# The mixer's first weight tiles are turned and split in attention's last head, and three blocks become one

## The edit

It does these things. The last unit of the output projection gets its own buffer for loading (the one that K and V weights used), and the unit before the last but one is split into a part of the context's buffers, so the three last units no longer share one. The buffers of later stages lie over those of attention that the last head no longer reads. During the last head SyncE loads the tiles for dt, B and C, two x and two gate tiles and the vectors; VectorE turns the dt, B and C tiles between its groups of probabilities, ScalarE and GpSimd split them, and the layer norm of batch 0 and the turn and split of the first x tile follow in the same block. The layer norm of batch 1 and the mixer head become the start of the mixer block. There, TensorE goes from the three head projections to those of the first x and the first gate tile, and the second x tile is projected ahead of the first scan. The convolution of B and C has the mixer's form (three instructions over both batches, none for padding) in place of eight, six of them chained. The rest of the mixer's steps and the mixture of experts are as before.

```diff
--- before.py
+++ after.py
...
     HEADS = BATCH * KVH
     PAIRS_OF_HEADS = HEADS // 2
@@ -157,6 +94,7 @@
     FILLS = SB // 2
     UNITS = 2 * KVH
...
@@ -201,8 +140,10 @@
         return (a.v_hi if hi else a.v_lo)[:, 4 * n:4 * n + 4, :].rearrange("p i d -> p (i d)")
 
     def wo_split(u, hi):
-        if u == 2 * HEADS - 1:
+        if u == LAST:
             return (a.wv_hi if hi else a.wv_lo)[:, :, :, :].rearrange("p k j d -> p (k j d)")
+        if u == LAST - 2:
+            return a.ctx_hi[:, 2, DM:2 * DM] if hi else a.ctx_lo[:, 1, DM:2 * DM]
         return (a.w_hi if hi else a.w_lo)[:, :]
 
     def values(i, n, hi):
...
                 load_wo(2 * after)
                 load_wk(after + 2)
                 load_wo(2 * after + 1)
+                if after == HEADS - 2:
+                    sp.wait_ge(wk_lo, HEADS)
+                    sp.wait_ge(wv_lo, HEADS)
+                    sp.dma_start(a.kv_nat[:, :, :, :].rearrange("p w k d -> p (w k d)"), Wo[(UNITS - 1) * P:UNITS * P, :]).then_inc(last_loaded, 16)
+            sp.wait_ge(k_filled, CH * HEADS)
+            for w in range(3):
+                load_head_tile(sp, m, in_proj, w)
+            mixer_load_rows(sp, m, in_proj, 0, 0, 0)
+            sp.wait_ge(scores_filled, 2 * CH * HEADS)
+            load_vectors(sp)
+            sp.wait_ge(m.head_turned, 1)
+            mixer_load_rows(sp, m, in_proj, 1, 0, 1)
+            sp.wait_ge(m.head_turned, 2)
+            mixer_load_rows(sp, m, in_proj, 0, 1, 0)
+            sp.wait_ge(m.head_turned, 3)
+            mixer_load_rows(sp, m, in_proj, 1, 1, 1)
 
...
 
             def split_wo(u):
-                if u < 2 * HEADS:
+                if u == LAST:
+                    pool.wait_ge(last_hi, 1)
+                    pool.tensor_tensor(wo_split(u, False), a.kv_nat[:, :, :, :].rearrange("p w k d -> p (w k d)"),
+                                       wo_split(u, True).bitcast(F32), ALU.subtract).then_inc(last_lo, 1)
+                elif u < LAST:
                     pool.wait_ge(wo_hi, u + 1)
...
                 split_wo(2 * second + 1)
                 split_wk(after + 1)
                 split_wo(2 * after)
+            for w in range(3):
+                n = KD * m.head_count[w]
+                s, at = m.head_to[w]
+                pool.wait_ge(m.head_hi, w + 1)
+                pool.tensor_tensor(m.w_lo[:, s, at, 0:n], m.head_wt[w][:, 0:n], m.w_hi[:, s, at, 0:n].bitcast(F32),
+                                   ALU.subtract).then_inc(m.head_lo, 1)
+            pool.wait_ge(m.hi_x, 1)
+            pool.tensor_tensor(m.w_lo[:, 0, 0, :], m.wt[:, 0, :], m.w_hi[:, 0, 0, :].bitcast(F32), ALU.subtract).then_inc(m.lo_x, 1)
...
-                if u < 2 * HEADS:
+                if u < LAST:
                     act.wait_ge(wo_loaded, 16 * u + 16)
                     if u == 0:
                         act.wait_ge(q_filled, UNITS)
-                    elif u < 2 * HEADS - 1:
+                    elif u == LAST - 2:
+                        act.wait_ge(k_filled, CH * HEADS)
+                    elif u == LAST - 1:
+                        act.wait_ge(out_filled, u - 1)
+                    else:
                         act.wait_ge(out_filled, u)
...
                 hi_q(second)
-                hi_p(first, range(2, GR), after == KVH)
+                if after < HEADS:
+                    hi_p(first, range(2, GR), after == KVH)
+                else:
+                    hi_p(first, range(2, 5))
+                    hi_wo(LAST - 2)
+                    hi_p(first, range(5, GR))
                 hi_ot(first)
                 hi_wk(after)
                 hi_wv(after)
+                if after == HEADS:
+                    act.wait_ge(last_loaded, 16)
+                    act.wait_ge(v_filled, FILLS * PAIRS_OF_HEADS)
+                    act.activation(wo_split(LAST, True), a.kv_nat[:, :, :, :].rearrange("p w k d -> p (w k d)"), ACT.Copy).then_inc(last_hi, 1)
                 softmax(second, 0)
-                hi_wo(2 * first + 1)
+                hi_wo(2 * first + 1 if after < HEADS else LAST - 1)
                 softmax(second, 1)
                 if after == KVH:
                     for i in range(EARLY_TURNS - 2, SB - 2):
...
                 if after < HEADS:
+                    hi_q(after)
+                    hi_p(second, range(2, 4))
+                    hi_wv(after + 1)
+                    hi_p(second, range(4, GR))
+                    hi_wo(2 * second)
+                    hi_ot(second)
+                    if after == KVH:
+                        hi_k(after)
                     v_steps(p + 1)
-                else:
-                    hi_wo(2 * second + 1)
+
+            def hi_head(w):
+                n = KD * m.head_count[w]
+                s, at = m.head_to[w]
+                act.wait_ge(m.head_turned, w + 1)
+                if w == 0:
+                    act.wait_ge(out_filled, LAST - 1)
+                act.activation(m.w_hi[:, s, at, 0:n], m.head_wt[w][:, 0:n], ACT.Copy).then_inc(m.head_hi, 1)
+
+            last = HEADS - 1
+            act.wait_ge(m.ln_var, 1)
+            act.activation(t.std[:, 0:1], t.meanvar[:, 0, 1:2], ACT.Sqrt, bias=t.eps[:, 0:1]).then_inc(m.ln_std, 1)
+            hi_p(last, range(2))
+            hi_head(0)
+            hi_p(last, range(2, 4))
+            hi_head(1)
+            hi_p(last, range(4, 6))
+            hi_head(2)
+            hi_p(last, range(6, GR))
+            hi_ot(last)
+            for g in range(2):
+                act.wait_ge(m.ln_turned, g + 1)
+                act.activation(t.xn_hi[:, 4 * g:4 * g + 4, 0:SEQ], A[g][:, :].rearrange("p (k s) -> p k s", k=4),
+                               ACT.Copy).then_inc(m.ln_hi, 1)
+            act.wait_ge(m.turned_x, 1)
+            act.activation(m.w_hi[:, 0, 0, :], m.wt[:, 0, :], ACT.Copy).then_inc(m.hi_x, 1)
 
...
                             ready_mask(1)
                         if f == 5 and after == KVH:
                             add_out(0)
-                else:
-                    lo_ot(second)
-                    add_out(1)
+
+            def head_rows(w):
+                s, at = m.head_slot[w]
+                return m.nat[:, s, at, 0:KD * m.head_count[w]]
+
+            def turn_head(w, half):
+                if half == 0:
+                    dve.wait_ge(m.head_tiles[w], 64)
+                n = KD * m.head_count[w]
+                return turn_blocks(dve, m.head_wt[w][:, 0:n], head_rows(w), 2 * half, 2 * half + 2, m.head_count[w] // Q)
+
+            c_mix = Chain(dve, m.ln_chain)
+            last = HEADS - 1
+            dve.wait_ge(out_read, 2)
+            for n in range(2):
+                ins = dve.bn_stats(t.stats[:, 0, n, :], t.x_res[:, 0, n * HALF:(n + 1) * HALF])
+            c_mix.link(ins)
+            dve.bn_aggr(t.meanvar[:, 0, :], t.stats[:, 0, :, :]).then_inc(m.ln_var, 1)
+            inverse_sum(last)
+            lo_p(last, range(2))
+            turn_head(0, 0).then_inc(m.head_turned, 1)
+            lo_p(last, (2,))
+            turn_head(1, 0)
+            lo_p(last, (3,))
+            turn_head(1, 1).then_inc(m.head_turned, 1)
+            lo_p(last, (4,))
+            turn_head(2, 0)
+            lo_p(last, (5,))
+            turn_head(2, 1).then_inc(m.head_turned, 1)
+            lo_p(last, (6, 7))
+            dve.wait_ge(m.ln_std, 1)
+            c_mix.link(dve.reciprocal(t.rstd[:, 0:1], t.std[:, 0:1]))
+            dve.tensor_scalar(blocks_by_quad(m.xn), by_quad(t.x_res[:, 0, :]), t.meanvar[:, 0, 0:1], t.rstd[:, 0:1],
+                              ALU.subtract, ALU.mult).then_inc(m.ln_xn, 1)
+            scale_out(last)
+            lo_ot(last)
+            dve.wait_ge(m.head_lo, 2)
+            dve.wait_ge(m.rows_loaded[0][0], 64)
+            turn_blocks(dve, m.wt[:, 0, :], m.nat[:, 0, 0, :], 0, 4, 4).then_inc(m.turned_x, 1)
+            for g in range(2):
+                dve.wait_ge(m.ln_hi, g + 1)
+                at = (slice(None), slice(4 * g, 4 * g + 4), slice(0, SEQ))
+                dve.tensor_tensor(t.xn_lo[at], A[g][:, :].rearrange("p (k s) -> p k s", k=4), t.xn_hi[at].bitcast(F32),
+                                  ALU.subtract).then_inc(m.ln_lo, 1)
+            add_out(1)
 
...
                 pe.wait_ge(ot_lo, h + 1)
                 if h == KVH and j == 0:
                     pe.wait_ge(out_read, 2)
@@ -873,7 +919,8 @@
                     project_k(after, (2,))
                     weigh_values(second, between=lambda: project_k(after, (3,)))
                 else:
-                    weigh_values(second, between=lambda: project_out(first, 1))
+                    project_out(first, 1)
+                    weigh_values(second)
                 if after < HEADS:
                     for f in range(FILLS):
                         project_v(p + 1, f)
...
                         if f == 4:
                             project_out(second, 1)
                 else:
+                    pe.wait_ge(m.ln_xn, 1)
```

(194 more changed lines are left out.)

314 lines of the change are left out of this document (49 added, 265 removed).

## The program it belongs to

```python
x = x + xattn(_layernorm(x), ctx_1024, mask, Wq, Wk, Wv, Wo)      # 16 heads, 8 KV heads, head dim 128
x = x + ssm_forward(_layernorm(x), ...)
x = x + ffn(_layernorm(x), ...)                                    # 16 experts, top 6, and a shared one

def ssm_forward(input_states, in_proj_w, conv_w, conv_b, A_log, dt_bias, D, norm_w, out_proj_w):
    proj = input_states @ in_proj_w.T                              # (8512, 1024) weight
    gate, hBC, dt = jnp.split(proj, [INTER, INTER + CONV_DIM], axis=-1)   # 4096, 4096 + 2 * 128, 64
    x = conv1d_causal(hBC, conv_w, taps=4)
    hBC = silu(x + conv_b)
    hs, Bmat, Cmat = jnp.split(hBC, [INTER, INTER + N_], axis=-1)
    A = -jnp.exp(A_log)
    dt = jax.nn.softplus(dt + dt_bias)
    Gm = einsum('bclhn,bcshn->bclsh', C, B); L = exp(segsum(A * dt))
    y = einsum('bclsh,bcshp->bclhp', Gm * L, hs * dt) + D * hs
    yg = y * silu(gate)
    yn = norm_w * (yg * rsqrt(mean(yg * yg) + EPS))
    return yn @ out_proj_w.T
```

## Where the time went without the edit

| | |
|---|---|
| median of 3 runs | 2045.98 us (2044.58 to 2046.93) |
| the profiled execution's own time | 2044.85 us |
| span of its profile | 2043.0 us |
| TensorE busy | 1945.7 us (95%) |
| VectorE, ScalarE, GpSimd busy | 1251.6, 902.2, 870.0 us |

### Profiler output for the unedited kernel

The page is one execution under the profiler, slowest core; times in us unless marked ns, Lnnn a source line. Parts: engine busy times, 40 slices in busy tenths (PEclk is TensorE's granted clock), DMA queues, the critical chain, the costliest instruction groups (busy, mean ns, idle before and its releaser), DMA issues. The chain is left out here.

```text
span 2043.0 us, 35274 instructions
## 1 busy us (share of the span) xinstructions
PE 1945.7 (95%) x13422; PEld 1793.3 (88%) x13422; DVE 1251.6 (61%) x2235; ACT 902.2 (44%) x1369; POOL 870.0 (43%) x445
## 2 busy tenths in 40 slices
PE   7999999699999984899999989999999999999998
PEld 7989889588988973799999879999999999999998
DVE  5354444345354354687877878666666666666664
ACT  5343443334343343445555544444444444444442
POOL 0011121011111201456555545666666666666664
PEclk9999999899999997899999989999999999999999
DMA  7311111221111103555469569999999999999990
GB/s 221 99 32 42 37 37 52 63 62 42 42 37 32 37 21 87 149 146 145 135 163 212 122 124 179 183 195 187 187 187 194 187 189 191 189 195 189 186 185 22
DMA packets 335205, 254.56 MB, mean 125 GB/s; under 512 B 52244, under 2 KB 325718, under 8 KB 335032
## 3 DMA queue, kind: packets, MB, share of 16 engines
q1 hardware_dynamic: 335032, 252.25, 59.3%
HBM read 251.14 MB, written 1.05 MB: 123 GB/s over the span
## 5 line engine op out<-in xcount | busy, mean ns | idle before, releaser
L1576 POOL TENSOR_TENSOR f_w_lo<-f_wt,f_w_hi 128x1024 fp32r<-128x1024 f32 x198 | 537.4, 2714 | 311.0 <-ACT f_w_hi L1572 306.8
L70 PE MATMUL bank<-t_xn_hi,f_w_hi 128*128 128x256 f32 x2120 | 598.3, 282 | 12.8 <-DVE f_w_lo L1303 9.0
L72 PE MATMUL bank<-t_xn_hi,f_w_lo 128*128 128x256 f32 x2120 | 594.3, 280 | 0.0
L71 PE MATMUL bank<-t_xn_lo,f_w_hi 128*128 128x256 f32 x2120 | 594.3, 280 | 0.0
L70 PEld LDWEIGHTS bank<-t_xn_hi,f_w_hi 128*128 128x128 f32 x2120 | 401.7, 189 | 19.5 <-DVE f_w_lo L1303 9.3
L71 PEld LDWEIGHTS bank<-t_xn_lo,f_w_hi 128*128 128x128 f32 x2120 | 401.8, 190 | 5.1
L72 PEld LDWEIGHTS bank<-t_xn_hi,f_w_lo 128*128 128x128 f32 x2120 | 401.3, 189 | 0.0
L1572 ACT ACTIVATE f_w_hi<-f_wt 128x1024 fp32r<-128x1024 f32 x297 | 314.1, 1057 | 81.5 <-DVE f_wt L1562 81.4
L1562 DVE STREAM_TRANSPOSE f_wt<-f_nat 128x512 f32<-128x512 f32 x396 | 245.7, 677 | 0.0
L1761 DVE TENSOR_TENSOR f_sgc<-bank,r_comb 128x256 f32<-128x256 f32 x99 | 42.0, 424 | 256.8 <-ACT bank L1677 252.0
L1677 ACT ACTIVATE bank<-bank 128x256 f32<-128x256 f32 x99 | 36.4, 368 | 335.7 <-PE bank L72 335.4
(11 more groups left out here) (288 smaller groups left out, 4134.9 us busy)
## 6 DMA issues: line engine op xcount, KB each, us to landing
f_nat<-in_L_ffn_w SPq DMA_DIRECT2D x352, 256.0 KB, 6.7
m_nat<-in_L_attn_in_proj_w SPq DMA_DIRECT2D x256, 128.0 KB, 3.0
f_cols<-in_L_ffn_w SPq DMA_DIRECT2D x64, 512.0 KB, 11.4
a_w_nat<-in_L_xattn_Wo SPq DMA_DIRECT2D x32, 512.0 KB, 3.6
m_nat_c<-in_L_attn_out_proj_w SPq DMA_DIRECT2D x32, 512.0 KB, 4.2
f_cols<-in_L_ffn_w SPq DMA_DIRECT2D x32, 384.0 KB, 8.4
f_nat<-in_L_ffn_shared_w SPq DMA_DIRECT2D x44, 256.0 KB, 6.5
a_p<-in_L_xattn_Wq SPq DMA_DIRECT2D x16, 512.0 KB, 5.9
```

The source lines that it names most:

```text
L70: pe.matmul(out, sh, mh, start=first and i == 0, stop=False)
L71: pe.matmul(out, sh, ml, start=False, stop=False)
L72: mm = pe.matmul(out, sl, mh, start=False, stop=last and i == n - 1)
L1576: return eng.tensor_tensor(f.w_lo[:, at.par, w, :], f.wt[:, at.par, w, :], f.w_hi[:, at.par, w, :].bitcast(F32), ALU.subtract)
```

## Timing with the edit

Run time went down by 1.0%.

The changed kernel took 2023.47 us (median of 4 runs, 2021.25 to 2026.9) beside 2045.28 us for the kernel before (4 runs, 2043.81 to 2046.93): a ratio of 0.9897, 95% interval 0.9885 to 0.991, or 21.8 us less. The forecast of 2019 us (range 2011 to 2027) was right in its direction and its range held the time; it was 4.5 us too low.

The account below looks back on a forecast made before the run. Between attention and mixer, chains of small steps on other engines were taken to set the time while TensorE starves. Savings 7 - 4 + 8 + 13 + 3 = 27 us; 2045.98 - 27 = 2019 us, range 2011 to 2027.

Parts of the forecast that it names:

- Up to the residual: Last output projection: private buffers remove a 6.8 us wait for split weights; residual about 7 us earlier, less 4 us.
- the payback: Attention's last head: turning and splitting two and a half weight tiles, with the extra table load, costs 4 us.
- From residual to first projection: Between attention and mixer: half the layer norm and the head tiles' preparation leave; 15.9 us becomes 7 to 8, 8 saved.
- From first projection to first scan: Mixer start: x and first gate projections run beside the VectorE chain; 36.3 us becomes about 23, 13 saved.
- its 23 us: Count of what is left from the mixer's first projection to its first scan, about 23 of 36.3 us.
- The first steps: Mixer's first step: it no longer holds two projections of 2.9 us each; half of that, 3 us, should show.

## Review

### Why the prediction was right, and which steps of it missed

**The main cause of the 21.8 us.** Between attention and the mixer TensorE had stood behind chains of load, turn, split and norm that ran one after the other, and the change took parts of them out of the series. From the last exponential of attention to the mixer's third scan the two traces have 103.84 and 82.78 us. Three parts make nearly all of the 21.1 us: 6.1 up to the residual (the sum that the layer norm reads), 7.7 from there to the mixer's first projection, 6.5 from there to the first scan. Two of the causes were isolated. With the last units of the output projection sharing their buffers again, the kernel took 2032.23 us in place of 2023.47, and TensorE waited 5.5 us again between the two last units. With the head tiles (the weight tiles for dt, B and C) turned and split behind the layer norm it took 2028.11 us, and with the same work in the same block beside the norm 2020.68 us; of that, 1.9 us are the first projection's wait in series, and 2.2 us came behind it, by the trace for the most part from a standstill of VectorE beside GpSimd.

The third part, 6.5 us, no run isolates; it is read from the two traces. Before, TensorE's longest wait of the seam was for the low part of the first x tile's weights, which VectorE made behind its whole chain for B, C, dt and the decays. Of the waits of TensorE before, 735 to 860 us:

```profile
PE bank L70 <- DVE f_w_lo L1303: 9.0, 1, 9.0
```

After the change that tile is ready early, and TensorE is busy 8.95 of the 9.0 us from 786 to 795 us with the third head projection and those of the first x and gate tiles, beside the chain.

**What is not the cause.** That the head tiles are turned inside attention's last head gives nothing that shows: with their turns and splits beside the mixer's layer norm the kernel was 2.8 us faster (2020.68 us, with intervals that overlap). What counts is that the preparation has something to hide under, and the norm of batch 1 is enough.

**Up to the residual: the payback was put too high.** The prediction took off the 6.8 us that TensorE waited for the last unit's split weights, as 7 us, and gave back 4 us for the turns, splits and table load in the last head. With the buffers shared again the stretch took 30.63 us beside 22.56, so the buffers were worth 8.1 us. The same 30.63 us beside the 28.65 us of the kernel before say what the rest of the new head cost: 2.0 us, half of the term. What the turns and splits alone cost depends on the clock of the head that they are put in: without them it took 18.70 us in an execution where TensorE had the full clock and 21.08 us in one that started at half, with them 22.56 us at either, so 3.9 or 1.5 us. The granted clock of the old head was 0.87 over 750.3 to 763.5 us; that this is why it lost only 2.0 us is argued, and no run shows it.

**From residual to first projection: right.** Forecast 8 us saved, measured 7.7. One batch's layer norm is left, with the tiles ready under it. The parts that were put back one at a time make 4.5 us of it: 2.6 us for the norm of batch 0 behind attention (1 us of it is left at the third scan, and the time, 2025.31 us, is not clear of the changed kernel's), and 1.9 us for the tiles in series. The other 3 us or so are not isolated: the start of separate blocks, the rearranging of the tiles on ScalarE (2.95 us before) and their turns on TensorE (4.2 us before) went with the change, and none was tried by itself; nor was the new form of the convolution of B and C, behind the first projection.

**From first projection to first scan: the step that failed.** Forecast 13 us saved (about 23 us left), measured 6.5 (29.8 us left). Two things were missed.

First, the order on TensorE. The prediction counted the x projection and the first gate projection as running beside the VectorE chain. The second x projection, which the change puts ahead of the first scan, has no term there: its cost in this place was put at nothing. It can't run beside that chain, as it writes the bank of the first x projection and waits until the first x tile has been made from it. The timeline has 2.6 us of waiting for its low part, which VectorE makes last of all, and then 4.8 us for its 24 matmuls at a granted clock of 0.57, while the scan's weights had been ready since 801.8 us. With that projection behind the scan the first scan came 5.7 us earlier, 24.1 us after the first projection, and the kernel took 2018.17 us: this one step is 5.7 of the 6.8 us between 23 and 29.8. With its low part made in an idle piece of VectorE the first scan came 4.2 us earlier (3.3 of them by the edit, the rest by the clock ahead of it) and the kernel took 2020.01 us.

Second, the clock. The first two head projections took 8.15 us at a granted clock of 0.67, where all three took 8.75 us at 1.00 before. They are on the path: ScalarE waited 5.3 us for the second of them, and VectorE's convolution of B stands behind ScalarE.

```profile
786.17 0.56 ACT L1163 ACTIVATE m_zbc<-bank,m_convb,m_convw 128x256 f32<-128x256 f32 x1 [5.31 <-PE bank L72]
```

The window of the changed kernel:

```profile
777.86:786.01 8.15, 8.15 (x49) 8.02 (x49) 3.42 (x8) 1.84 (x3) 2.37 (x1) 0.67 0.48 131
```

The one before, over its three projections:

```profile
792.85:801.60 8.75, 8.71 (x74) 8.45 (x72) 1.42 (x3) 2.26 (x3) 0.00 (x0) 1.00 0.53 127
```

About 2.4 us are lost by that, an estimate: 48 matmuls 0.12 us apart would be 5.8 us. The starts of two of them at half clock, then of two of the third projection at full clock:

```profile
778.13 0.41 PE L71 MATMUL bank<-t_xn_lo,f_w_hi 128*64 128x256 f32 x1
778.35 0.41 PE L72 MATMUL bank<-t_xn_hi,f_w_lo 128*64 128x256 f32 x1
...
786.97 0.28 PE L72 MATMUL bank<-t_xn_hi,f_w_lo 128*128 128x256 f32 x1
787.09 0.28 PE L70 MATMUL bank<-t_xn_hi,f_w_hi 128*128 128x256 f32 x1
```

They start 0.21 us apart at half clock, and 0.118 us apart at full clock (five steps from 786.50 to 787.09 us). The Trainium skill, "TensorE: Matmul & The Clock Gate", section "Wait — 56ns, not 53.3ns?", puts the start-to-start time of matmuls at their columns over 1.2 GHz while the array is cold and over 2.4 GHz plus 2.5 ns once warm; for 256 columns an estimate by it is 0.213 and 0.109 us. The trace agrees at half clock and is 0.009 us above it at full clock, where the measurement decides.

Why the clock was low there stays open. Ahead of the projections the old kernel had TensorE turn the head tiles for 4.1 us without a pause, and in the changed one it was busy only 1.97 of the 3.8 us ahead. But in the kernel with the tiles behind the norm TensorE stood idle for the 4.1 us ahead, and the same two projections took 7.0 us at 0.81. The 2.4 us and the 5.7 us are together more than the 6.8 us missed; the prediction doesn't say what its 23 us were made of, so how much of the clock it had counted isn't known.

**The first steps: overrated.** 3 us were forecast for two projections fewer in the first step. Both had only moved: the gate's into the idle time of the VectorE chain, the x tile's to the place directly ahead of the first scan. The first scan-to-scan time fell from 11.75 to 10.03 us, and the next rose from 11.26 to 12.20, so that 0.8 us was left at the third scan. In the first step TensorE waits 3.8 us for the split of the output columns: the projections had filled that wait before. Behind the wait TensorE began the second step at half clock, its first nine matmuls of the x projection 0.21 us apart. Work taken from an engine that then waits is not time saved.

**The sum.** Up to the residual the prediction saved 3.1 us too little, and in the three stretches behind it 9.0 us too much (0.3, 6.5 and 2.2). By the traces 21.1 us were saved of the 27 forecast, by the medians 21.8. That the first miss took back a third of the others is luck: with that stretch sized right, the forecast would have been 3 us further off.

### What to carry to other kernels

Between two dense stages, first look for work that stands in series without having to: the last units that share a buffer, a preparation that waits for a norm. Where such work is hidden mattered less here than that it is hidden. A chain of short steps that wait for each other, such as a norm, leaves its engines idle between them and hid the turns at 0.6 us; in the attention head, whose pace the same engines set, they cost 1.5 to 3.9 us. When work moves ahead of a step that starts a long chain, check what it waits for and which bank it needs: a projection that can't start early only delays that step.

### What the runs showed of the hardware that was not expected

VectorE stood still while GpSimd worked. In the kernel with the tiles behind the norm, two small VectorE instructions (64x32) took 4.43 us together; in the kernel before they took 0.37 us, and 0.36 us in the kernel with the tiles beside the norm, where GpSimd was idle. VectorE's timeline, then GpSimd's, same run:

```profile
777.93 4.43 DVE L1267 TENSOR_SCALAR m_dcol<-f_wt 64x32 f32<-64x32 f32 x2
```

```profile
777.61 4.72 POOL L1043 TENSOR_TENSOR f_w_lo<-f_wt,f_w_hi 128x1024 fp32r<-128x1024 f32 x2 [0.34 <-ACT f_w_hi L1135]
```

They began 0.32 us behind two GpSimd products and ended with them, at 782.36 and 782.33 us; the first of the two had ended at 780.01 us, beside 779.97 us for GpSimd's first. The Trainium skill, "SBUF — State Buffer", section "Who interferes with whom", says that VectorE and GpSimd share a pair of ports as an exclusive lock, that `tensor_scalar` can take it in its two-port modes and a `tensor_tensor` with both inputs in SBUF needs its read side, and that whichever comes second blocks for the whole instruction. The trace agrees for this pair. The second x tile's split in the changed kernel fits it too: 2.08 us, begun 1.0 us before GpSimd ended the scan's weights, beside 1.22 us in the kernel that makes it before the first convolution, where GpSimd was idle. So about 0.9 us of the 2.6 us wait ahead of the second x projection is this. A third place is the changed kernel's last head. The split of the last unit's weights, which the private buffers let GpSimd do early, runs there from 748.55 to 750.91 us, and VectorE's `tensor_scalar` of 128x2, 0.23 us in the median of its 16, took 1.47 us and ended at 750.94 us. With the buffers shared it took 0.23 us.

The granted clock of one and the same code in the last head (749 to 757 us) was 0.64 in one execution and 1.00 in another, and the stretch up to the residual took 21.08 and 18.70 us. A difference of that size between two profiled kernels is not yet an effect of their edits; the stage in which it arises has to be looked at.
